# Second attention: another order of a pair's work on TensorE, VectorE and ScalarE, and a zero product in bf16

**Profile.** How to read it: one execution, slowest core, us unless ns; L and a number is a source line. 1 busy time by engine, 2 the same in 40 slices (tenths; PEclk the granted TensorE clock), 3 DMA queues, 4 the chain that set the end, 5 groups by cost and what they waited for, 6 DMA issues and landing times.

```text
span 575.0 us, 11503 instructions
## 1 busy us (share of the span) xinstructions
PE 537.9 (94%) x3551; PEld 308.6 (54%) x3551; DVE 480.7 (84%) x1195; ACT 409.9 (71%) x1025; POOL 333.3 (58%) x347
## 2 busy tenths in 40 slices
PE   7999998999999999878999999999999999999895
PEld 6543433443443434455557666666665666665673
DVE  4978898899889885498999889989889897899754
ACT  3038788878978777577787878687877787868612
POOL 6144769428522674145685667983769864757600
PEclk9969999999999999998999999999999999999999
DMA  5663220511411000037767677767776767686811
GB/s 151 221 206 98 87 65 9 184 38 36 145 51 64 1 2 1 0 82 172 202 156 192 168 196 165 187 164 203 168 191 162 199 165 197 165 216 155 211 29 36
DMA packets 39932, 73.92 MB, mean 129 GB/s; under 512 B 10048, under 2 KB 16576, under 8 KB 39744
## 3 DMA queue, kind: packets, MB, share of 16 engines
q1 hardware_dynamic: 33344, 59.91, 40.1%
q10 hardware_dynamic: 6528, 13.28, 8.6%
HBM read 12.47 MB, written 7.86 MB: 35 GB/s over the span
## 4 chain that ended last, share of the span: by engine, by line
PE 38%; issue 4%; DVE 4%; ACT 3%; ACTq 1%; POOL 1%; POOLq 0%; DVEq 0%
PE ps L911 10%; PE ps L952 9%; PE ps L978 4%; PE ps L346 4%; PE ps L348 3%; PE ps L347 3%; PE ps L932 2%; ACT probs L1560 2%; DVE stack L1255 1%; PE ps L408 1%; DVE ps L1268 1%; ACTq L636 1%; PE ps L975 1%; PE ps L339 1%; DVE probs L1279 1%
## 5 line engine op out<-in xcount | busy, mean ns | idle before, releaser
L1175 DVE TENSOR_REDUCE neg_max<-ps 128x1 f32<-128x512 f32 x256 | 161.4, 684 | 20.8 <-PE ps L767 19.6
L1490 ACT ACTIVATE probs<-ps 128x512 f32<-128x512 f32 x256 | 138.9, 609 | 37.8 <-PE ps L774 37.5
L1560 ACT ACTIVATE probs<-ps,neg_max_b 128x512 f32<-128x512 f32 (+3 forms) x256 | 132.2, 533 | 30.7 <-DVE neg_max_b L1268 30.4
L1268 DVE CUSTOM_DVE_ANT_0 ps<-ps,causal_mask 128x512 f32<-128x512 f32 (+3 forms) x256 | 118.6, 505 | 28.1 <-PE ps L911 27.5
L1279 DVE STREAM_TRANSPOSE probs<-probs 128x1024 f32<-128x1024 f32 (+1 forms) x124 | 104.1, 839 | 0.0
L911 PE MATMUL ps<-stack 64*128 64x512 f32 (+3 forms) x768 | 94.0, 350 | 5.9 <-ACT probs L1560 5.9
L767 PE MATMUL ps<-stack,q_stack 32*128 32x512 f32 x256 | 79.0, 507 | 9.5 <-DVE neg_max L1175 8.6
L774 PE MATMUL ps<-q_stack,stack 32*128 32x512 f32 x256 | 81.5, 502 | 1.3 <-DVE xn_lo L1211 1.3
L911 PEld LDWEIGHTS ps<-stack 64*128 64x128 f32 x768 | 57.5, 186 | 40.9 <-issue 29.8
L767 PEld LDWEIGHTS ps<-stack,q_stack 32*128 32x128 f32 x256 | 31.3, 185 | 81.9 <-DVE neg_max L1175 57.0
L797 PE MATMUL ps<-probs,v_a 128*32 128x512 f32 x512 | 69.1, 611 | 4.1 <-ACT probs L1490 3.0
(11 more groups left out here) (180 smaller groups left out, 928.5 us busy)
## 6 DMA issues: line engine op xcount, KB each, us to landing
probs<-probs SPq DMA_DIRECT2D x252, 104.0 KB, 2.6
q_stack<-probs SPq DMA_DIRECT2D x120, 104.0 KB, 2.6
probs<-probs ACTq DMA_DIRECT2D x84, 104.0 KB, 2.7
q_stack<-probs ACTq DMA_DIRECT2D x40, 104.0 KB, 2.8
stack<-rows_k SPq DMA_DIRECT2D x15, 256.0 KB, 2.7
q_stack<-rows_q SPq DMA_DIRECT2D x15, 256.0 KB, 3.0
rows_k<-stack SPq DMA_DIRECT2D x13, 256.0 KB, 3.0
rows_q<-stack SPq DMA_DIRECT2D x12, 256.0 KB, 3.2
```

The costliest lines, as they stand in the source:

```text
L1175: dve.tensor_reduce(c.neg_max[:, s % 2, j + a, qt:qt + 1], ps[:, n_bank(("N", s, i, a)), :], AX_X, ALU.max, negate=True).then_inc(c.n_free, 1)
L1268: dve.tensor_tensor_reduce(out=s, in0=s, in1=c.causal_mask[:, S - w:S], scale=-1.0, scalar=FLOAT_MAX, op0=ALU.add, op1=ALU.min, accum_out= ...
L1490: act.activation(probs(j + a, kt), ps[:, t_bank(("T", n, a)), :], ACT.Exp, scale=SCALE_A)\
L1560: act.activation(p_rows(t)[:, a, :], ps[:, 2 * (i % 2) + a, 0:w], ACT.Exp, scale=-1.0, bias=c.neg_max_b[:, h, t:t + 1], accum_out=c.sum_b[ ...
```

**Old kernel.**

| what | value |
|---|---|
| time, median of 3 runs (lowest to highest) | 580.96 us (580.88 to 581.25) |
| profiled execution: its own time, its span | 576.78 us, 575.0 us |
| busy: TensorE, VectorE, ScalarE, GpSimd | 537.9, 480.7, 409.9, 333.3 us |
| 392 to 428 us (second attention): TensorE, VectorE, ScalarE busy | 36.00, 30.50, 28.90 us of 36.00 |
| the same stretch: granted TensorE clock | 1.00 |
| a pair with a V projection, first scores to next pair's first scores | 401.66 to 411.34 us |
| in it, projection of next Q and K; V projection (six products of 512 columns each) | 402.56 to 404.17; 407.75 to 409.34 us |
| in it, scores of 256 columns; output product; turning of reciprocals | 407.19 to 407.75; 409.82 to 410.81; 410.81 to 411.34 us |
| in it, start of a maximum of 256 columns; start of its exponential; start of the next exponential | 408.49; 409.03; 409.50 us |

**Task.**

```python
x = x + attn_a(layernorm(x))      # 16 heads of 8 channels
x = x + ffn(layernorm(x))         # token mixing, squared relu, sigmoid gate
x = x + attn_b(layernorm(x))      # below
x = x + ffn(layernorm(x))

def attn_b(x):                    # s = 512, 16 heads of 64
    Q, K, V = heads(x @ Wqkv_w.T + Wqkv_b)
    scores = einsum('bhqd,bhkd->bhqk', Q, K) / sqrt(64) + causal_mask
    z = exp(scores - max(scores))
    S = z / (sum(z) + ghost)
    return einsum('bhqk,bhkd->bhqd', S, V) @ Wo_w.T + Wo_b
```

**Modification.** Each pair's work is put in another order on three engines. TensorE: score tiles 0 and 1, the values of three pairs before, score tiles 2 and 3, then the projection of the next pair's Q and K, the output product, the turning of reciprocals, and the V projection or the mixing. The widths of the four score tiles go from 512, 384, 256, 128 to 512, 128, 384, 256 columns. VectorE and ScalarE follow: `low` and `high` of the next pair come after the maxima and exponentials of all four tiles, and the blocks of tile 2 are turned in the next pair's step. The banks of even and odd V projections are exchanged. The product that clears bank 4 once a batch is done in bf16.

```diff
--- before.py
+++ after.py
@@ -615,7 +615,7 @@
         at = 2 * CAUSAL + (2 + n % 3) * QUADS * RUN
         return flat[:, at:at + QUADS * RUN].rearrange("p (g r) -> p g r", g=QUADS)
 
-    TILE_OF = (3, 2, 1, 0)
+    TILE_OF = (3, 0, 2, 1)
 
     def tile_of(i):
         return TILE_OF[i]
@@ -675,7 +675,7 @@
         return flat[:, at:at + S] if n < ALL - 1 else last_turned(5)
 
     def value_bank(v):
-        return 7 if v % 2 else 5
+        return 5 if v % 2 else 7
 
     def value_tile(v):
         return v % TILES, v % (2 * TILES) // TILES
@@ -960,9 +960,9 @@
                 tok = slice(t * P, (t + 1) * P)
                 col = 2 * HEADS * HD_B + half * S
                 if v % 2 == 0:
+                    pe.wait_ge(c.qb_lo, n + 2)
+                else:
                     pe.wait_ge(c.kb_lo, n + 2)
-                else:
-                    pe.wait_ge(c.qb_lo, n + 2)
                 three_passes(pe, ps[:, value_bank(v), :], (c.xn_hi[:, tok], c.xn_lo[:, tok]),
                              (c.wb_hi[:, col:col + S], c.wb_lo[:, col:col + S])).then_inc(c.vb_ps, 1)
 
@@ -972,7 +972,8 @@
                 pe.wait_ge(c.o_normal, n + 1)
                 if p == 0:
                     wait(pe, c.b_added, b)
-                    pe.matmul(ps[:, 4, :], c.causal_mask[0:SQ, 0:P], c.causal_mask[0:SQ, :], start=True, stop=False)
+                    zeros = c.causal_mask[0:SQ, 0:S - P].bitcast(BF16)
+                    pe.matmul(ps[:, 4, :], zeros[:, 0:P], zeros[:, 0:S], start=True, stop=False)
                 for t in range(TILES):
                     tok = slice(t * P, (t + 1) * P)
                     mm = pe.matmul(ps[:, 4, tok], out_at(n)[:, tok], c.wob[:, p, :],
@@ -1051,18 +1052,23 @@
                 m = mix[2 + b]
 
                 scores(n, 0)
+                scores(n, 1)
                 if n == 0:
                     pe.wait_ge(c.oa_sb, STEPS)
-                if n + 1 < ALL:
-                    project_next(n)
-
-                scores(n, 1)
-                if n == 0:
                     turn_batch(B - 1)
                 if n >= 3:
                     all_values(n - 3)
 
                 scores(n, 2)
+                scores(n, 3)
+                if n + 1 < ALL:
+                    project_next(n)
+                if n >= 4:
+                    output_product_b(n - 4)
+                if n >= 3:
+                    turn_reciprocals(n - 3)
+                if n == 0:
+                    output_product(B - 1)
                 if p in VALUE_STEPS:
                     for v in (0, 1):
                         project_values_b(n, values_before(n) + v)
@@ -1081,14 +1087,6 @@
                     m.values(pe, 5)
                     if b == B - 1:
                         mix[6].turn_input(pe, 7)
-
-                scores(n, 3)
-                if n >= 4:
-                    output_product_b(n - 4)
-                if n >= 3:
-                    turn_reciprocals(n - 3)
-                if n == 0:
-                    output_product(B - 1)
 
             pe.wait_ge(c.ident_loaded, 16)
             keep_clock_with_identity(10)
@@ -1358,29 +1356,24 @@
                 maxima_b(n, 0)
                 if n == 0:
                     divide_last_group()
+                maxima_b(n, 1)
                 if n >= 1:
+                    turn_squares(n - 1, 2)
                     turn_squares(n - 1, 3)
-
-                maxima_b(n, 1)
-                if n + 1 < ALL:
+                if p == 4 and b > 0:
+                    add_output_b(b - 1)
+
+                maxima_b(n, 2)
+                maxima_b(n, 3)
+                if n < ALL - 1:
+                    turn_squares(n, 0)
                     low(n + 1, 0, c.qb_hi, c.qb_lo)
                     low(n + 1, 1, c.kb_hi, c.kb_lo, 5)
-                if n < ALL - 1:
-                    turn_squares(n, 0)
-                if p == 4 and b > 0:
-                    add_output_b(b - 1)
-
-                maxima_b(n, 2)
-                if n < ALL - 1:
                     turn_squares(n, 1)
                 if p == 7:
                     m.gate(dve, 5)
                 if p == 6 and b + 1 < B:
                     input_low_b(b + 1)
-
-                maxima_b(n, 3)
-                if n < ALL - 1:
-                    turn_squares(n, 2)
                 if n == 0:
                     add_output(B - 1)
                 if p == 3:
@@ -1631,20 +1624,24 @@
                 b, p = divmod(n, PAIRS)
                 m = mix[2 + b]
 
-                if n + 1 < ALL:
-                    high(n + 1, 0, c.qb_ps, c.qb_hi)
-                    high(n + 1, 1, c.kb_ps, c.kb_hi, 5)
                 exponentials_b(n, 0)
                 exponentials_b(n, 1)
                 if n == 0:
                     keep_turned(B - 1)
+                if n >= 3:
+                    keep_output_b(n - 3)
                 if n >= 1:
                     exchange(act, n - 1, 3, (0, 1))
-                if n >= 3:
-                    keep_output_b(n - 3)
+
                 exponentials_b(n, 2)
                 if n >= 1:
                     exchange(act, n - 1, 3, (2, 3))
+                exponentials_b(n, 3)
+                if n + 1 < ALL:
+                    high(n + 1, 0, c.qb_ps, c.qb_hi)
+                    high(n + 1, 1, c.kb_ps, c.kb_hi, 5)
+                if n >= 3:
+                    keep_reciprocals(n - 3)
                 if p == 3:
                     m.keep_input(act, 5)
                 if p == 5:
@@ -1658,9 +1655,6 @@
                 if p in VALUE_STEPS:
                     for v in (0, 1):
                         keep_values_b(values_before(n) + v)
-                if n >= 3:
-                    keep_reciprocals(n - 3)
-                exponentials_b(n, 3)
                 if p == 5:
                     m.square(act)
```

More of the change, by code:

```diff
@@ L1360, in step_b @@
                     divide_last_group()
+                maxima_b(n, 1)
                 if n >= 1:
+                    turn_squares(n - 1, 2)
                     turn_squares(n - 1, 3)
-                maxima_b(n, 1)
-                if n + 1 < ALL:
-                    low(n + 1, 0, c.qb_hi, c.qb_lo)
-                    low(n + 1, 1, c.kb_hi, c.kb_lo, 5)
-                if n < ALL - 1:
-                    turn_squares(n, 0)
                 if p == 4 and b > 0:
@@ L1373, in step_b @@
                 maxima_b(n, 2)
+                maxima_b(n, 3)
                 if n < ALL - 1:
+                    turn_squares(n, 0)
+                    low(n + 1, 0, c.qb_hi, c.qb_lo)
+                    low(n + 1, 1, c.kb_hi, c.kb_lo, 5)
                     turn_squares(n, 1)
```

**Estimate beforehand.** TensorE was taken to bound the kernel at 9.58 us a pair; idling 1.2 us for the split Q and K makes the loop 10.2 to 10.3 us, 0.6 to 0.7 more, over 31 pairs about +20: 601 us, 587 to 612.

**After the run.** The kernel now needs 14.2% more time.

The changed kernel takes 664.39 us (661.09 to 672.25, four runs) against 580.92 us (580.74 to 581.25, four runs): a ratio of 1.142 with a 95% interval of 1.138 to 1.146. The longest of its runs, 672.25 us, was in a slower state of the core (mean granted clock 0.917, the others 0.928 to 0.933) and is not in the ratio. The change makes the kernel 83 us slower. The prediction had the direction, and 20 of the 83 us.

A forecast was written before the change was run, and what follows sets the result against it.

The forecast's parts named there:

- 20 of the 83 us: Whole kernel: the predicted loss, 0.6 to 0.7 us a pair over 31 pairs, about +20 us; slower had chance 0.83.
- TensorE bounds the kernel before, and the change opens a wait for the split Q and K: Second attention: TensorE never idle before, pairs every 9.58 us; after, it idles 1.2 us for Q or K split off its bank.
- From the end of the 384-wide scores to the released bank 4.5 us, ahead of mixing 0.7 us more: Second attention: maximum, exponentials, bias copy, residue and restart take 4.5 us before V; mixing waits for K, 0.7 us later.
- The sum: 384-wide tile's end to restart: 0.12 + 0.70, 2 x 0.56 + 2 x 0.47, 0.70, 0.1 + 0.70, 0.1, in all 4.5 us.
- the loop of 10.2 to 10.3 us that was forecast: Second attention, one pair: 0.9 + 0.3 + 2.3 + 0.7 + 4.5 + 1.5 = 10.2 us; steps with mixing about 10.3.
- The clock stays: Second attention's pairs: the prediction does not mention the clock and has no term for a slower one.
- the late projection, which the sum had at 0.6 to 0.7: Second attention: projection of next Q and K behind the second burst makes a pair 0.6 to 0.7 us longer than 9.58.
- Fewer switches save 0.4 to 0.6 us a pair: TensorE, second attention: two score bursts, each about 0.25 us beyond its columns, take 0.4 to 0.6 us off a pair.
- The bf16 zero product takes off 0.45 us four times, and falls into the wait: TensorE, second attention: at most about 0.45 us of 0.64 saved, four times, but the gain falls into idle time.
- The 9.58 us between pairs: Second attention before: average pair spacing, from the L975 product once in eight pairs, 284.8 to 514.8 us for 24.
- The other side, 564 us: Split Q arrives before TensorE asks, TensorE stays the bound, 0.5 us a pair plus zero product come off; faster 0.14.

**Why the direction was right and the size was not.**

**The main cause.** The change made the kernel 83 us slower (580.9 to 664.4 us), because the projection of the next pair's Q and K went behind both score bursts, and its bias copies on ScalarE behind all exponentials of the pair and four DMA issues. The V projection and the mixing reuse the two PSUM banks of that projection, and may not start before VectorE has formed the residue out of them. TensorE, which waited 2.1 us in all from 285 to 560 us before, waits 67.7 us for this residue from 285 to 630 us after. With that projection, its bias copies and its residue alone put back behind the first burst the kernel took 588.7 us. With the projection left where the change put it, and only ScalarE's list in another order, it took 614.4 us (the four DMA issues moved behind the bias copies) and 593.1 us (the bias copies ahead of the last exponentials too). So the late place on TensorE costs most of it only through ScalarE's list, and the DMA issues in that list cost 50 of the 83 us.

**TensorE bounds the kernel before, and the change opens a wait for the split Q and K.** Right: the waits after are all ahead of V and mixing, and all for that residue.

**From the end of the 384-wide scores to the released bank 4.5 us, ahead of mixing 0.7 us more.** This is the step that failed. For mixing it makes 5.2 us, and 6.2 us were measured in a pair with mixing: its 384-wide maximum starts at 430.20 us, 0.1 us behind the end of the scores, and mixing at 436.29 us. The sum took the start of the maximum to the exponential as 0.70 us and the four exponentials as 2.06 us; they were 1.56 and 2.35 us. The rows that it came from are of ScalarE's arithmetic; the four DMA issues in the same list weren't in it. They could be seen in the diff, between the exponentials. The first two wait for the turned blocks of the previous pair, of which the change had put one more into this step of VectorE, and then take 1.42 us; the other two push the exponentials apart by 0.3 us. With the issues behind the bias copies alone the kernel took 614.4 us, 50 us less, and a pair 10.42 us: the loop of 10.2 to 10.3 us that was forecast is the one without the issues (10.20 us in such a pair with a V projection, 428 to 438 us).

**The clock stays.** Not said in so many words, but the sum had every piece at full clock. Behind some of the waits the granted clock was 0.50 for over 3 us; the mean from 300 to 500 us fell to 0.92, with the DMA issues moved it was 1.00. With zero products filling the wait in seven of eight pairs the burst behind it took 1.18 us again (2.11 with the change). The mean clock came back to 0.96, a pair got from 12.32 to 11.94 us, and the time was not measurably better (662.2 us). So of the 2.76 us by which a pair grew (9.56 to 12.32), 1.90 went with the issues moved. Of these 1.17 are seen directly in ScalarE's timeline, 0.4 came back with half of the lost clock, and the 0.3 left, which may be the other half, were not told apart. The other 0.86 are the late projection, which the sum had at 0.6 to 0.7.

**Fewer switches save 0.4 to 0.6 us a pair.** Right in size, and swallowed: the two bursts take 1.18 and 1.15 us, the four single ones took 0.90, 0.72, 0.56 and 0.48 us, and projection, output product, reciprocals and V in a row 4.52 us after 4.72 (1.61, 0.99, 0.53, 1.59 us before; 1.50, 0.89, 0.53, 1.60 after). That is 0.53 us. The Trainium skill's page "TensorEngine Tiling (Array Packing)", Key Properties, says that a change of tiling mode drains TensorE; the rows agree, with four switches a pair in place of eight and about 0.13 us for each, if all that was saved is theirs. Even with the projection put back behind the first burst the gain was not seen in the time (588.7 us), where the largest wait was that of the V projection for its bank (9.4 us).

**The bf16 zero product takes off 0.45 us four times, and falls into the wait.** The size was off: 0.74 us each, as the fp32 product is two instructions that together hold TensorE for 1.05 us and not the 0.64 us of one. Alone in the kernel before it gave about 3 us (578.4 us, by the interval 1 to 5.5 us less). The 9.58 us between pairs came from the same row: its last start, 514.8 us, is that of a second instruction, and from first to first it is 9.56 us. That the gain was lost in the changed kernel was not tried by itself.

**The other side, 564 us.** It wanted ScalarE and VectorE to deliver before TensorE asks. Neither of the two orders that took most of the wait away came there: 588.7 us with the projection back behind the first burst, 593.1 us with ScalarE's list reordered.

**What to carry to other kernels.**

When a change takes a piece of work away from the end of a list, walk through the loop that it closes on every engine in turn, and count on each everything that stands in its list ahead of the piece: DMA issues and what they wait for too, which no busy time shows. Before grouping work to save switches (0.5 us a pair here), see which bank the grouped work reuses, and how much independent work still stands between its writer and its next user. A wait of TensorE of 2 to 3 us a pair costs more than its length, as the clock can fall behind it: here 0.4 us a pair came back when most of the waits were filled, and a time 2 us lower, which is not clear of the noise.

**What was not expected of the hardware.**

- Two DMA issues of ScalarE back to back lasted 1.42 us, and its next exponential came 0.84 us later than without them (1.56 and 0.72 us after the start of its maximum). Most single ones last 0.5 to 0.6 us, the longest 1.56. Where they stand behind an activation, as at 431.93 us, they partly overlap with it.
- The clock's loss is smaller than the wait that it follows: with most of the waits filled and half of the lost clock back, the kernel was as slow (662.2 against 664.4 us). A kernel with all of them filled was not run.
- A product of 32 rows with 512 columns of fp32 is two instructions, 1.05 us; its bf16 form is one, 0.31 us.
